# Product moves of 2 KB pieces, a 64x64-tile inverse step, and the last step's tables built on the chip

**Trace summary.** One profiled execution on the slowest core, in us unless ns is written; L12 is line 12 of the kernel. 1 busy time (PEld: TensorE's weight loads), 2 busy tenths in 40 slices (PEclk: granted clock), 3 DMA queues, 4 the chain that ended last, 5 costly groups with the idle time before them and its releaser, 6 DMA issues.

```text
span 359.4 us, 9525 instructions; the slowest of 8 cores (348.9 to 359.4 us)
## 1 busy us (share of the span) xinstructions
PE 287.5 (80%) x4043; PEld 224.4 (62%) x4043; DVE 211.0 (59%) x338; ACT 180.5 (50%) x291; POOL 73.8 (21%) x69
## 2 busy tenths in 40 slices
PE   0969859979988899978797899797599699833593
PEld 0455459736834788866676788675387488622592
DVE  1867796898590966636465767473256466442162
ACT  0789982548365877635454766364265376100000
POOL 4400640994643200111010011110011011100000
PEclk9999987989989999989899999998789989985599
DMA  7995800040003967895929799959375825492035
GB/s 155 316 314 198 214 0 2 4 97 6 0 0 61 191 133 121 149 176 92 131 58 178 115 150 127 214 80 90 63 132 96 135 41 89 93 102 37 9 136 223
DMA packets 30861, 40.70 MB, mean 113 GB/s; under 512 B 6992, under 2 KB 27954, under 8 KB 30322
## 3 DMA queue, kind: packets, MB, share of 16 engines
q1 hardware_dynamic: 26114, 35.84, 47.4%
q0 software_dynamic: 4032, 3.71, 8.6%
q10 hardware_dynamic: 672, 0.52, 1.3%
HBM read 18.06 MB, written 8.45 MB: 74 GB/s over the span
## 4 chain that ended last, share of the span: by engine, by line
PE 53%; issue 6%; DMA 5%; DVE 2%; ACT 1%; ACTq 1%
PE mixed L1089 19%; PE ring L1069 18%; PE x_bank L1063 5%; PE ring L1101 5%; PE ring L1119 5%; DMA xn<-xn 3%; DVE xn L1183 1%; DMA w_in<-wf 1%; PE ring L1108 1%; ACTq L994 1%; ACT hf L1204 0%; DVE x L1196 0%; ACT packed L1204 0%; DVE wf L1200 0%; DVE xs L1155 0%
## 5 line engine op out<-in xcount | busy, mean ns | idle before, releaser
L1204 ACT ACTIVATE hf<-ring 128x512 f32<-128x512 f32 x131 | 71.9, 595 | 81.8 <-PE ring L1069 81.6
L1191 DVE COPY hf<-ring 128x512 f32<-128x512 f32 x125 | 81.1, 685 | 52.1 <-PE ring L1069 52.0
L1069 PE MATMUL ring<-v_mov,m_sta 128*128 128x128 f16 x1024 | 72.9, 226 | 9.1 <-issue 7.7
L1069 PEld LDWEIGHTS ring<-v_mov,m_sta 128*128 128x128 f16 x1024 | 62.4, 101 | 19.9 <-issue 14.4
L1089 PE MATMUL mixed<-hf,xs 128*32 128x128 f32 x2046 | 72.4, 282 | 2.9 <-issue 2.8
L1089 PEld LDWEIGHTS mixed<-hf,xs 128*32 128x32 f32 x2046 | 54.4, 112 | 10.8 <-issue 4.9
L1051 POOL DMA_DIRECT2D w_in<-wf x28 | 19.6, 703 | 173.9 <-DVE wf L1200 173.7
L1204 ACT ACTIVATE xs<-x_bank 64x256 f32<-64x256 f32 x62 | 37.7, 608 | 1.8 <-PE x_bank L1063 0.7
L1101 PE MATMUL ring<-xn,inv 128*64 128x256 f32 x128 | 19.5, 422 | 22.9 <-issue 10.1
L1196 DVE TENSOR_TENSOR x<-ring,x 128x392 f32<-128x392 f32 x32 | 17.5, 563 | 22.6 <-PE ring L1119 13.9
L426 PE MATMUL ring_b<-signs_padded,conv_w 128*128 128x448 bf16 x126 | 26.5, 370 | 3.6 <-DVE x L800 3.6
(11 more groups left out here) (115 smaller groups left out, 289.2 us busy)
## 6 DMA issues: line engine op xcount, KB each, us to landing
xn<-xn SPq DMA_DIRECT2D x62, 128.0 KB, 2.8
z_in<-signals_scratch SPq DMA_DIRECT2D x32, 128.0 KB, 6.5
signals_scratch<-w_in SPq DMA_DIRECT2D x7, 512.0 KB, 7.3
w_in<-wf POOLq DMA_DIRECT2D x28, 128.0 KB, 8.4
out_dram<-x SPq DMA_DIRECT2D x2, 1568.0 KB, 5.7
w_in<-in_c_fwd SPq DMA_DIRECT2D x4, 512.0 KB, 13.4
fwd<-in_c_both SPq DMA_DIRECT2D x16, 128.0 KB, 6.4
inv<-in_c_inv SPq DMA_DIRECT2D x16, 128.0 KB, 8.2
```

Source lines behind the costliest of these rows:

```text
L1069: mm = nc.tensor.matmul(bank[:, 128 * i:128 * i + 128], m_sta[:, 4 * k + i, :], v_mov[:, 2 * UF * u:2 * UF * u + 2 * UF], start=True, stop ...
L1191: copy(hf[u % 2][:, :, :, 4 * k:4 * k + 4], bank.rearrange("p (e r f) -> p f r e", r=2, f=UF)).then_inc(saved[name], 1)
L1204: saver(act, "act", lambda dst, src: nc.scalar.activation(dst, src, ACT.Copy))
```

**Timings so far.**

- time, median of 3 runs: 360.3 us
- the profiled execution's own time: 361.19 us
- its span on the slowest core (core 0): 359.4 us
- spans of the 8 cores: 348.9 to 359.4 us
- mean granted TensorE clock, by core: 0.920 to 0.936
- TensorE busy in matmuls: 287.5 us (80%)
- VectorE, ScalarE, GpSimd busy: 211.0, 180.5, 73.8 us
- DMA packets: 30861, of which 27954 under 2 KB
- first part (transforms, convolution): 0 to about 115 us
- 16 units: about 126 to 329 us
- last step: from 336.55 us

**Task.**

```python
x = x + conv_ref(ln_c(x), ...)               # 3x3 binary convolution, batch norm, residual
t = to_tokens(x)                             # (32, 3136 tokens, 64 channels)
t = t + ffn_ref(ln_t(t), sigma, phi, M_u, M_phi_plus, M_phi_minus, log_weights, gumbel)
# ffn_ref: for each of 4 branches, over the first T, T/2, T/4, T/8 tokens
Vf = rfft(phi, n=4096);  Uf = rfft(u, n=4096)            # and of u * (-1)**t
U_plus = irfft(Vf * Uf)[:sl]                             # causal convolution with 16 filters
out = einsum('btkd,k,kde->bte', U_plus, sigma**.25, M_plus)   # + minus part + 3 delays
y = sum(stack(branches) * hard_choice(log_weights + gumbel))
```

**Patch.** The products of images 0 and 1 go to partitions 0 to 63 and those of images 2 and 3 to partitions 64 to 127, with real and imaginary parts side by side, in pieces of 2 KB instead of 1 KB. The inverse step is done in tiles of 64x64: 16 matmuls of 128 columns over 64 partitions a unit (with sums over the two parts), into two banks of the ring, instead of 8 of 256 columns over 128. Its table is now the same for every slot but slot 0, so it is loaded once; the rotation of slot s by a is put into the last step's tables, one for each a (98 columns each), which GpSimd builds in 12 operations of 128x784. The last two units' results move in whole tiles, as the others do. Pair 0's turned tokens are now taken in the first part, among the `z` chunks, and pair 1's while the first matrices are built.

```diff
-        s2[2 * s, 0:NB], s2[2 * s + 1, 0:NB] = np.cos(th), -np.sin(th)
-
-    a = np.arange(NA)
+        base[2 * s], base[2 * s + 1] = (np.cos(th), -np.sin(th)), (-np.sin(th), -np.cos(th))
+        turn[2 * s:2 * s + 2] = np.cos(2 * np.pi * s * a / NFFT), np.sin(2 * np.pi * s * a / NFFT)
...
-        ci, si = 2 * c.T / NFFT, 2 * sn.T / NFFT
+        ti = 2 * np.pi * np.outer(a, slot_frequencies(s) - s) / NFFT
+        ci, si = 2 * np.cos(ti).T / NFFT, 2 * np.sin(ti).T / NFFT
...
+    inv = np.tile(inv.reshape(2, 2, 64, 64).transpose(2, 0, 1, 3).reshape(64, 256), (2, 1))
...
-    return order + all_of("conv", 1) + all_of("tr", 1) + all_of("z", 0) + all_of("z", 1)
+    order += all_of("conv", 1) + all_of("tr", 1) + all_of("z", 0)
+    z, turned = all_of("z", 1), all_of("xt", 0)
+    order += turned[0:2]
+    for c in range(NTOK):
+        order += z[c:c + 1] + turned[c + 2:c + 3]
+    return order
...
+            def turn_xn(q, c, bank):
+                for j in range(ACH):
+                    mm = nc.tensor.transpose(bank[:, NB * j:NB * j + NB], xn[q][:, c, 128 * j:128 * j + 128],
+                                             ident[0:NB, 0:NB])
+                return mm
...
-                link(nc.vector.scalar_tensor_tensor(keep["last"][:], first_row, branch_length[:],
-                                                    s2.unsqueeze(1).to_broadcast([NROW, NMASK, 128]),
-                                                    ALU.is_lt, ALU.mult))
+                for k in range(2):
+                    link(nc.vector.scalar_tensor_tensor(keep["last"][:, k], first_row, branch_length[:],
+                                                        base[:, k:k + 1].to_broadcast([NROW, NMASK, NB]),
+                                                        ALU.is_lt, ALU.mult))
...
+            def add_turned(q, c):
+
+                dve.wait_ge(ready["xt"], until("xt", q, c))
+                v = x[q][:].rearrange("p (b a) -> p b a", a=NA)[:, :, ACH * c:ACH * c + ACH]
+                y = bank_of("xt", q, c)[:, 0:ACH * NB].rearrange("p (a b) -> p b a", a=ACH)
+                nc.vector.tensor_tensor(v, y, v, ALU.add).then_inc(saved["xt"], 1)
...
+            for c in range(NTOK):
+                add_turned(0, c)
...
-            out.append((("xt", 0, n // 2), "dve"))
+            out.append((("xt", 1, n // 2), "dve"))
...
-        if it == NUNIT:
-            out += [(("xt", 1, c), "dve") for c in TURNED[0]]
         if it >= 2:
-            out.append((("inv", it - 2, 0), "dve"))
-    out += [(("xt", 1, c), "dve") for c in TURNED[1]] + [(("inv", NUNIT - 1, 0), "dve")]
-    out += [(("xt", 1, c), "dve") for c in TURNED[2]]
+            out += [(("inv", it - 2, ip), "dve") for ip in range(2)]
+    out += [(("inv", NUNIT - 1, ip), "dve") for ip in range(2)]
...
-        inv = [sb(f"inv{i}", [128, UNIT_SLOTS, 64]) for i in range(2)]
+
+        inv = sb("inv", [128, 2, 2, 64])
+        turn = sb("turn", [NROW, 2, NA])
...
-        yt = [t.rearrange("p (i s e) -> p i s e", i=NIMG, e=CH) for t in moves[2:4]]
+
+        yt = [t.rearrange("p (i r s e) -> p i r s e", i=2, r=2, e=CH) for t in moves[2:4]]
+        last = keep["xn"][1][:, 0:NA * NB].rearrange("p (a b) -> p a b", b=NB)
+        part = keep["xn"][1][:, NA * NB:(NA + MASKG) * NB].rearrange("p (a b) -> p a b", b=NB)
...
         def move_y(eng, u, images):
             wait_saved(eng, "mix", u, PARTS - 1)
             if u >= 2:
-                wait_ready(eng, "inv", u - 2, 0)
+                wait_ready(eng, "inv", u - 2, 1)
             for i in images:
-                eng.dma_start(yt[u % 2][:, i].rearrange("p s e -> p (s e)"),
+                half = slice(64 * (i // 2), 64 * (i // 2) + 64)
+                eng.dma_start(yt[u % 2][half, i % 2].rearrange("p r s e -> p (r s e)"),
                               y_sb[u % 2][NIMG_ORDER[i]:128:NIMG].rearrange("p g r s e -> p (g r s e)")
                               ).then_inc(y_moved[u % 2], 16)
 
-        def move_w_rows(eng, u, t):
-
-            wait_saved(eng, "inv", u, 0)
-            for r in range(2 * TILE_SLOTS):
-                row = 2 * (UNIT_SLOTS * u + TILE_SLOTS * t) + r
-                eng.dma_start(w_in[row:row + 1], wf[u % 2][NA * r:NA * r + NA, t]).then_inc(tail_moved[u % 2], 16)
+        def move_w(eng, u, t, moved):
+            row = 2 * (UNIT_SLOTS * u + TILE_SLOTS * t)
+            eng.dma_start(w_in[row:row + 2 * TILE_SLOTS].rearrange("p a n -> p (a n)"), wf[u % 2][:, t]
+                          ).then_inc(moved, 16)
...
-            def load_inv(u):
-                sp.dma_start(inv[u % 2][:].rearrange("p s n -> p (s n)"), d["c_inv"][u]).then_inc(inv_loaded[u % 2], 16)
...
-            for u in range(2):
-                load_inv(u)
+            sp.dma_start(inv[:].rearrange("p k r n -> p (k r n)"), d["c_inv"]).then_inc(inv_loaded, 16)
+            sp.dma_start(turn[:].rearrange("p k a -> p (k a)"), d["c_turn"]).then_inc(turn_loaded, 16)
             for u in range(NUNIT):
                 if u % Z_UNITS == 0 and u // Z_UNITS + 2 < NUNIT // Z_UNITS:
                     store_signals(u // Z_UNITS + 2)
@@ -1029,12 +1050,10 @@
                     load(u + 2)
                 if u >= 1:
                     move_y(sp, u - 1, range(NIMG))
-                if u >= 2:
-                    wait_ready(sp, "inv", u - 2, 0)
-                    load_inv(u)
             move_y(sp, NUNIT - 1, (0, 1))
-            for u in (NUNIT - 2, NUNIT - 1):
-                move_w_rows(sp, u, 0)
+            for ip in range(2):
+                wait_saved(sp, "inv", NUNIT - 1, ip)
+            move_w(sp, NUNIT - 1, 0, tail_moved)
...
-            for u in range(NUNIT - 2):
-                wait_saved(pool, "inv", u, 0)
+
+            def build_last(g):
+
+                tokens, shape = slice(MASKG * g, MASKG * g + MASKG), [NROW, MASKG, NB]
+                masked = [keep["last"][:, k, g:g + 1].to_broadcast(shape) for k in range(2)]
+                by = [turn[:, k, tokens].unsqueeze(2).to_broadcast(shape) for k in range(2)]
+                if g:
+                    pool.wait_ge(last_built, 3 * g)
+                nc.gpsimd.tensor_tensor(part, masked[0], by[0], ALU.mult).then_inc(last_built, 1)
+                nc.gpsimd.tensor_tensor(last[:, tokens], masked[1], by[1], ALU.mult).then_inc(last_built, 1)
+                pool.wait_ge(last_built, 3 * g + 2)
+                nc.gpsimd.tensor_tensor(last[:, tokens], last[:, tokens], part, ALU.add).then_inc(last_built, 1)
+
+            pool.wait_ge(turn_loaded, 16)
+            wait_ready(pool, "xt", 1, NTOK - 1)
+            for g in range(NMASK):
+                build_last(g)
+            for u in range(NUNIT - 1):
+                for ip in range(2):
+                    wait_saved(pool, "inv", u, ip)
                 for t in range(UNIT_TILES):
-                    row = 2 * (UNIT_SLOTS * u + TILE_SLOTS * t)
-                    pool.dma_start(w_in[row:row + 2 * TILE_SLOTS].rearrange("p a n -> p (a n)"), wf[u % 2][:, t]
-                                   ).then_inc(w_moved[u % 2], 16)
+                    move_w(pool, u, t, w_moved[u % 2])
...
-            def back(u, bank):
+            def back(u, banks):
+
                 pe.wait_ge(y_moved[u % 2], 16 * NIMG * (u // 2 + 1))
-                pe.wait_ge(inv_loaded[u % 2], 16 * (u // 2 + 1))
-                for t in range(UNIT_TILES):
-                    for sl in range(TILE_SLOTS):
-                        s = TILE_SLOTS * t + sl
-                        mm = nc.tensor.matmul(bank[64 * sl:64 * sl + 64, 256 * t:256 * t + 256], inv[u % 2][:, s, :],
-                                              yt[u % 2][:, :, s, :], start=True, stop=True,
-                                              tile_position=(0, 64 * sl))
-                mm.then_inc(chunk_ready, 1)
+                pe.wait_ge(inv_loaded, 16)
+                for s in range(0, UNIT_SLOTS, TILE_SLOTS):
+                    for r in range(2):
+                        for sl in range(TILE_SLOTS):
+                            for ip in range(2):
+                                half = slice(64 * ip, 64 * ip + 64)
+                                table = inv[half, int(u + s + sl == 0), r, :]
+                                out = banks[ip][64 * sl:64 * sl + 64, 64 * s:64 * s + 128]
+                                mm = nc.tensor.matmul(out, table, yt[u % 2][half, :, r, s + sl, :],
+                                                      start=(r == 0), stop=(r == 1),
+                                                      tile_position=(64 * ip, 64 * sl))
+                mm.then_inc(chunk_ready, 2)
...
-                    for s in range(2):
-                        pe.wait_ge(w_moved[s], 16 * UNIT_TILES * (NUNIT // 2 - 1))
-                        pe.wait_ge(tail_moved[s], 16 * 2 * UNIT_SLOTS)
+                    pe.wait_ge(last_built, 3 * NMASK)
+                    pe.wait_ge(w_moved[0], 16 * UNIT_TILES * (NUNIT // 2))
```

(55 more changed lines are left out.)

**Forecast.** TensorE was taken to set the pace in the frequency stage and transfers in its tail. The terms summed as 360.3 - 7 - 6 - 4 - 2 + 3 + 1 = 345 us, range 336 to 356.

**Outcome.** The kernel now needs 2.5% more time.

| | before | after |
|---|---|---|
| time, median | 359.7 us (4 runs, 358.96 to 361.41) | 366.4 us (4 runs, 365.18 to 370.06) |
| ratio after/before | | 1.0251, 95% interval 1.0181 to 1.0322 |
| mean span of the 8 cores, profiled run | 353.1 us | 359.6 us |
| DMA packets under 2 KB | 27954 | 17466 |

The median of before has one run more than the one given above. The forecast was 345 us, with a range of 336 to 356. Some executions of a kernel run some per cent longer, in part with the granted clock of one die lower; every ratio here leaves these out and is taken against runs of the kernel before from the same sitting (whose median was 361.1 us beside experiments 1 to 4, and 359.3 beside 5 and 6), so that it can differ from the quotient of two medians.

A forecast was written before the change was run, and what follows sets the result against it.

The forecast's parts named there:

- The inverse step takes 0.5 us instead of 1.01, 7 us in all: Frequency stage: 16 matmuls of 128 columns on four tiles save 0.5 us for each of 15 units, about 7 us.
- Half the pieces and no table loads give back 6 of 13 us of stalls: TensorE's stalls around the inverse step, read mostly as late product moves: about 6 us of 13 taken back.
- The last product move shortens by 4 us: Tail: pieces twice as long shorten the last product move, 11.43 us in the chain, by 4 us.
- Single moves and the shorter inverse give 2 us: Tail: single moves in place of row moves, and the shorter inverse step, save 2 us.
- The turned tokens cost 3 us, the copies and tables 1: First part: eight transposed chunks add about 3 us; the second inverse copy and GpSimd's twelve table operations add 1 us.
- The rival that I gave: Inverse step: tiles don't overlap, it takes about 2 us, 15 us more, stalls stay; about 368 us; slower-by-over-1% chance 0.06.

The follow-up runs named there:

- experiments 1 to 4: Changed kernel: 1 last unit's results in rows, 363.4 us; 2 result moves held back, 360.1; 4 all results in rows, 383.1. Kernel before: 3 held back, 347.7.
- 5 and 6: Kernel before, inverse step's 4 matmuls a unit written as 16: 5 with result moves held back, median 350.75 us; 6 without, 360.8 us.

**Why the prediction was wrong.**

**The outcome and its cause.** Product moves are the transfers that bring a unit's products to the partitions of its inverse step; result moves bring the inverse's results into rows for the last step. The change took nothing out of the stage of the 16 units that it was made for, because the new inverse step takes as long as the old (1.03 against 1.01 us) and the waits for product moves come from result moves under way at the same time, which it left in place (11.6 us of waits, 0.6 once the result moves were held back). And it lengthened the end. Averaged over the cores, the span grew by 6.5 us: 2.7 us between the inverse and the last step, where the last unit's results now go in two transfers of four rows (4 completion writes each, read as 4 DMA engines) and not in 8 of one row (16 completion writes each, read as 16 engines): with the row moves put back alone that stretch fell from 12.0 to 9.1 us, against 9.3 before. 3.7 us lie in the last two units' products, where the product moves of the last unit but two run among the result moves of the unit before it: with the result moves held back behind them that stretch fell from 16.9 to 12.9 us (13.2 before; without the delay a second profiled run had 15.8). 0.9 us come in the first part, where the turned tokens now are; that they are the cause was not tested. The middle stayed as it was, 170.1 against 171.1 us.

**"The inverse step takes 0.5 us instead of 1.01, 7 us in all": missed; this is the first failed step.** The rate was right, the count was not. I took 16 matmuls from the code and set them beside 8 and 32 from the profile; the description of the change mixes the two in the same way (in the code it is 16 for 4). The profile has two rows for each f32 matmul of the code: 4 in the code were 8 rows, 16 are 32. The new step is 32 rows of 128 columns on four tiles, just what the product step takes 1.01 us for, and it took 1.03. Half the contraction on each tile and twice the tiles leave the columns for each tile unchanged. By the profile's own rows the forecast would have been no gain.

**"Half the pieces and no table loads give back 6 of 13 us of stalls": missed.** The waits ahead of the inverse step were for late product moves, as I read them, 11.2 us a core; after the change they were 11.6. A packet of 1 KB takes 46 to 48 ns and one of 2 KB 88 to 89 ns (medians in the two traces), so half as many pieces are about the same work. What made them late was the other stream: holding the result moves back behind the next product moves took the waits from 11.2 to 2.2 us in the kernel before and that kernel to 347.7 us, 0.978 of its time (0.968 to 0.989), with pieces of 1 KB and all table loads in place; in the changed kernel the same lines took them from 11.6 to 0.6 us, and the time from 366.4 us (ratio to before 1.025) to 360.1 (1.015, 1.002 to 1.028).

**"The last product move shortens by 4 us": missed by most of it.** It went from 11.43 to 9.84 us on the slowest cores' chains; from the last product to the end of the inverse the cores' mean is 13.9 us against 13.5. Result moves of a unit before run beside it in GpSimd's queue; with the result moves of all units but the last two held back, that stretch took 8.7 us.

**"Single moves and the shorter inverse give 2 us": wrong sign.** Fewer, larger transfers cost 2.7 us there, and the inverse step did not get shorter. That it is for the number of engines is read from the completion writes; that it is the row moves is shown by putting them back.

**"The turned tokens cost 3 us, the copies and tables 1": too high.** The first `x` came 0.9 us later. Two copies of 419 ns for one of 692 and twelve GpSimd operations of 1.5 to 1.9 us hold nothing up that a stage shows.

**The rival that I gave (tiles that don't overlap, 368 us)** has the time nearly right by luck, for the mechanism is wrong: four tiles overlap as the product step's do (1.03 us for 32 rows of 128 columns, 1.01 there). Its own terms, 15 us more and no stalls taken back, add up to 373 us and not to 368.

**What is left open.** With the result moves held back, the changed kernel still takes 12 us more than the kernel before (360.1 against 347.7; mean spans 353.4 and 342.5): 7 us in the middle and 6.7 us before the last step, less 3.6 us in the tail's inverse, by the cores' means. The 6.7 us are, as the chain of one core reads, whole-tile moves and the wait of the last unit's copy for the held-back results of two units before. The 7 us are not explained. With the inverse step of the delayed kernel before written in as many matmuls, stalls inside runs of matmuls rose only from 11.2 to 12.8 us, where the changed kernel has 15.7; the middle rose to 166.8 us, but by an inverse step of 1.47 instead of 1.01 us, which the changed kernel does not have. Nor was it tested that the stalls are waits for instructions.

**What to carry to other kernels.**

Before counting what an instruction saves, count it in one currency: f32 matmuls of the code are two rows of the profile each here, and a step is sized by rows times columns for each tile. When a transfer is late, look for what else is under way in the same microseconds before making it cheaper; the order of two streams was worth 8 to 12 us in the kernel before (by the ratio and by the medians), and pieces of twice the size showed no gain. And look at how many completion writes a transfer makes: two transfers of four rows were slower here than eight of one.

**What the runs showed of the hardware.**

- A transfer with four rows on one side left 4 completion writes and took 9.98 us for 128 KB, beside one other; four transfers of 32 KB on each of two queues, 16 completion writes each, took 4.80 to 4.97 us from the last issue for the same bytes. From the end of the results' copy to the last step it was 10.2 us against 7.0 to 7.2.
- TensorE can stand for 2 to 6 us inside a run of matmuls that waits for nothing, at fixed places. These stalls were 8.8 us a core before, 9.3 us after, and 26.4 us when GpSimd issued 8 result transfers a unit in the changed kernel, with the same TensorE program but for its waits. The instruction queue moved 32 packets of 16 KB before and 35 after. The Trainium skill ("Runtime: NRT & Kernel Launch", the section on instruction fetch mechanics) says that the program comes in blocks of 16 KiB, 256 instructions, and that the cost is mostly hidden; the count agrees (4043 matmuls and 4043 weight loads, over 256, are 31.6, and 4427 of each are 34.6), the hiding doesn't hold in this kernel, by the 8.8 to 26.4 us of gaps, as far as they are fetches.
- Four f32 matmuls of the code are 8 matmul rows of the profile, and 16 are 32. 8 rows of 256 columns on two tiles took 1.01 us, 32 rows of 128 columns on four tiles 1.03, and 32 rows of 64 columns on two tiles 1.47.
- Holding back one stream of transfers made single transfers of the other slower in the median (3.0 to 6.4 us on core 0) and the kernel faster (ratio 0.978); the longest of them fell from 12.6 to 9.7 us.
